# Eight filler matmuls in place of five ahead of a vision-transformer block's first projection

## The chip, the cores and the metric

The kernel runs on one NeuronCore of a Trainium2 chip. The metric is the device time of one execution in microseconds (us); lower is better. Besides timed runs there is one execution taken by the hardware profiler, and all rows below come from that one.

## The reference, cut to what matters

One block of a vision transformer, in fp32. 64 images of 64x64x3 are cut into 16 patches each (768 values per patch), every patch is projected to 192 values, and a bias and a position embedding are added. A class token is put in front, so an image has 17 tokens. Then attention with 12 heads of 16 values, and a feed-forward stage in which each token walks a binary tree of 21 nodes, ten steps deep:

```python
    h = _L0_tok_ref(x, L0_tok_W, L0_tok_b, L0_tok_pos_emb)          # patches @ W + b + pos_emb
    h = jnp.concatenate([jnp.broadcast_to(cls_tok, (h.shape[0], 1, h.shape[2])), h], axis=1)
    h = h + _L0_attn_ref(_layernorm(h, axis=-1), L0_attn_w_qkv, L0_attn_b_qkv, L0_attn_w_out, L0_attn_b_out)
    h = h + _L0_ffn_ref(_layernorm(h, axis=-1), L0_ffn_weights_in, L0_ffn_weights_out)
```

The change touches none of this: it concerns matmuls whose result nobody reads.

## The kernel before, in words

The 64 images are worked through in four steps of 16 images, so of 256 patch tokens (two tiles of 128). The patch projection of a step, `project_patches(s)`, contracts the 768 values in six chunks of 128 for each of the two tiles: 12 matmuls with 192 columns. In the trace an fp32 matmul stands as two records of each kind, so one projection is 24 `MATMUL` and 24 `LDWEIGHTS` records.

Every engine has its own program, written out by hand, and the engines meet at semaphores only. The order on TensorE (PE) is the list of calls at the end of the kernel. It begins so: wait until VectorE (DVE) has cleared a 128x128 tile `idle` (line 547), run the filler matmuls (line 866, the helper `idle_matmuls` at line 631, recorded at L633), then `project_patches(0)` (recorded at L646), `turn_biases()` (L656), `turn_cls()` (L663), `project_patches(1)` (L650), and from there the small weight products, the first step's attention, and so on. A filler multiplies the cleared tile by itself, 128 columns, into PSUM bank 2, and nothing reads it. It waits for nothing but `idle`.

What those first calls wait for:

- `project_patches(0)` waits for the tile `first`, which holds the projection's weights and the first step's patches side by side. It comes in four pieces (chunk 0; chunk 1; chunks 2 and 3; chunks 4 and 5), issued in turn on SP's queue (L188) and ScalarE's (ACT) queue (L353).
- `turn_biases()` turns the query and key biases into a row. It waits for `small` (SP, L189), which holds an identity matrix and the biases.
- `turn_cls()` transposes the normalised class token `hnc`, which DVE writes at L428.
- `project_patches(1)` waits for the second step's patches, `x_sb`, 768 KB on SP's queue (L190).

DVE adds the bias and position to the first projection's result at L432, for which it first needs `posbias` (L565), and that waits for a transfer `pos` on ACT's queue.

Of the kernel before, what the change touches and what calls it, by code (L numbers as in the profile page):

```python
# [30 lines left out]
E = D + NODES  # L31
VW = C + HC
TF = 32
WARM = 5
CONSTS = 12

def vit_block(nc, first_in, x_in, posb, w_qkv, w_out_in, bvo, cls_tok, w_node, small_in, out_patch, out_cls):
# [10 lines left out]
    with ctx:  # L49
# [580 lines left out]
        def _(pe):  # L630
            def idle_matmuls(n):
                for _ in range(n):
                    pe.matmul(idleB[:, 0:P], idle[:], idle[:], start=True, stop=True)  # L633

            def project_patches(s):
                if s:
                    pe.wait_ge(in_x[s], 16)
                if s == 2:
                    pe.wait_ge(h_added, 1)
                if s == 0:  # L640
                    for k in range(KC):
                        for i, (a, b) in enumerate(FIRST):
                            if a == k:
                                pe.wait_ge(in_first[i], 16)
                        for t in range(2):
                            last = pe.matmul(embedB[s][:, t], patches[s][:, k, t * P:(t + 1) * P], wtok[:, k], start=(k == 0), stop=(k == KC - 1))  # L646
                else:
                    for t in range(2):
                        for k in range(KC):
                            last = pe.matmul(embedB[s][:, t], patches[s][:, k, t * P:(t + 1) * P], wtok[:, k], start=(k == 0), stop=(k == KC - 1))  # L650
                last.then_inc(pe_h, 1)
# [213 lines left out]
            pe.wait_ge(idle_set, 1)  # L865
            idle_matmuls(WARM)
            project_patches(0)
# [112 lines left out]
```

## Time and profile before

| | us |
|---|---|
| timed runs (2), median | 93.46 |
| timed runs, lowest and highest | 93.35, 93.56 |
| profiled execution, its own time | 90.64 |
| its span, first to last instruction | 88.6 |
| PE busy | 74.8 (84%) |
| DVE busy | 49.4 (56%) |
| ACT busy | 32.6 (37%) |
| mean granted TensorE clock | 0.944 |

The profiled execution's own time is 2.04 us above its span and 2.82 us below the median of the timed runs. PE is matmul, PEld is the weight load, which can lie beside a matmul. Times in the rows count from the span's start. A matmul's row begins when it is issued and overlaps with the next one, so what a series of matmuls takes is read from the distance of its ends, not from the sum of durations.
### The profile page before, as it was taken

To read this page: it belongs to the slowest core of one execution; us is meant where nothing else is said; L and a number is where in the kernel's file an instruction comes from. 1 tells how busy PE (TensorE), PEld (TensorE's weight loads), DVE (VectorE), ACT (ScalarE), POOL (GpSimd) and SP (SyncE) were. 2 spreads that over 40 slices of the span, in tenths; PEclk is the share of its full clock that TensorE was granted. 3 is DMA by queue.
4 is the path that set the end of the run, shared out by engine and by line. 5 is a ranking of instruction groups with operands and counts; after the bars stand their busy time and mean duration, and the time that the engine had idled before them with its cause. 6 is when DMAs were issued, how large, how long until landed. Compare 5 with 4: busy or idle time off the path is not lost.

```text
span 88.6 us, 2446 instructions
## 1 busy us (share of the span) xinstructions
PE 74.8 (84%) x993; PEld 63.5 (72%) x993; DVE 49.4 (56%) x152; ACT 32.6 (37%) x89; POOL 13.6 (15%) x26
## 2 busy tenths in 40 slices
PE   5799999999999998999996999975389996960540
PEld 5699599798988997889984898765367785730210
DVE  4502585661527645858300959095975675889530
ACT  0500210437500855170838526554094462031100
POOL 7980304302000303000000003000030000303000
PEclk9999999999999999999999999999965999999555
DMA  1999999400012152012344145302430000000333
GB/s 24 361 326 335 312 282 416 139 0 19 6 27 74 18 56 19 0 31 65 29 45 80 35 44 52 86 3 28 36 32 7 0 0 0 7 0 0 153 114 111
DMA packets 18030, 7.47 MB, mean 84 GB/s; under 512 B 15746, under 2 KB 17124, under 8 KB 18020
## 3 DMA queue, kind: packets, MB, share of 16 engines
q1 hardware_dynamic: 17508, 6.29, 29.4%
q10 hardware_dynamic: 512, 1.03, 3.6%
q8 instruction: 8, 0.13, 0.6%
q14 instruction: 2, 0.02, 0.1%
HBM read 5.67 MB, written 1.65 MB: 83 GB/s over the span
## 4 chain that ended last, share of the span: by engine, by line
PE 59%; DMA 15%; DVE 10%; SPq 7%; ACT 3%; issue 2%; DVEq 0%
PE ps L650 14%; DMA x_sb<-x_in 10%; PE ps L801 8%; PE ps L728 6%; PE ps L714 6%; PE ps L828 5%; PE ps L763 4%; PE ps L776 4%; SPq L219 3%; PE ps L816 3%; PE ps L740 3%; DMA vd<-v_scratch 3%; DMA v_scratch<-v_sb 2%; DVE dif L483 2%; DVE smax L480 2%
## 5 line engine op out<-in xcount | busy, mean ns | idle before, releaser
L650 PE MATMUL ps<-first,x_sb 128*128 128x192 f32 x72 | 12.3, 327 | 0.1
L650 PEld LDWEIGHTS ps<-first,x_sb 128*128 128x128 f32 x72 | 11.8, 190 | 0.4 <-DMA x_sb<-x_in 0.3
L801 PE MATMUL ps<-vd,pT 102*32 102x102 f32 x256 | 8.3, 278 | 1.3 <-DMA vd<-v_scratch 0.8
L250 POOL TENSOR_TENSOR rstd<-ve,mhalf 128x2 f32<-128x2 f32 (+1 forms) x4 | 2.9, 735 | 42.2 <-DVE ve L422 42.2
L801 PEld LDWEIGHTS ps<-vd,pT 102*32 102x32 f32 x256 | 6.3, 120 | 3.1 <-issue 1.6
L489 DVE RECIPROCAL rinv<-ps 128x24 f32<-128x24 f32 x8 | 2.5, 307 | 10.1 <-PE ps L801 10.1
L728 PE MATMUL ps<-hnT,wqk 96*128 96x256 f32 (+3 forms) x32 | 7.7, 382 | 0.0
L332 ACT ACTIVATE pT<-ps 102x512 f32<-102x512 f32 x7 | 4.1, 597 | 8.3 <-PE ps L776 8.3
L776 PE MATMUL ps<-small,ex 128*102 128x128 f32 x32 | 5.2, 294 | 2.2 <-DVE dif L483 2.2
L714 PE MATMUL ps<-wvx,hnT 96*128 96x213 f32 (+1 forms) x32 | 6.9, 356 | 0.0
L828 PE MATMUL ps<-wox,oT 96*128 96x213 f32 (+1 forms) x32 | 6.8, 353 | 0.0
L313 ACT ACTIVATE kdb<-ps,small 64x256 f32<-64x256 f32 x16 | 6.2, 465 | 1.2 <-PE ps L728 1.1
L241 POOL TENSOR_TENSOR rstd<-ve,mhalf 128x2 f32<-128x2 f32 (+1 forms) x5 | 3.3, 670 | 21.2 <-DVE ve L422 21.2
L480 DVE TENSOR_REDUCE smax<-ps 128x48 f32<-128x816 f32 x4 | 4.0, 1008 | 4.3 <-PE ps L763 4.3
L337 ACT ACTIVATE oT<-ps 96x256 f32<-96x256 f32 x8 | 4.9, 607 | 4.2 <-PE ps L816 4.2
L325 ACT ACTIVATE ex<-dif 128x408 f32<-128x408 f32 x8 | 3.9, 542 | 6.7 <-DVE dif L483 6.7
L728 PEld LDWEIGHTS ps<-hnT,wqk 96*128 96x128 f32 (+1 forms) x32 | 5.8, 189 | 0.8
L714 PEld LDWEIGHTS ps<-wvx,hnT 96*128 96x128 f32 (+1 forms) x32 | 5.5, 189 | 0.8 <-issue 0.5
L776 PEld LDWEIGHTS ps<-small,ex 128*102 128x102 f32 x32 | 3.8, 137 | 3.3 <-issue 3.0
L646 PE MATMUL ps<-first 128*128 128x192 f32 x24 | 5.6, 405 | 0.5 <-DMA first<-first_in 0.5
L828 PEld LDWEIGHTS ps<-wox,oT 96*128 96x128 f32 (+1 forms) x32 | 5.5, 190 | 0.6 <-issue 0.5
L646 PEld LDWEIGHTS ps<-first 128*128 128x128 f32 x24 | 5.3, 248 | 0.8 <-DMA first<-first_in 0.8
(106 smaller groups left out, 127.0 us busy)
## 6 DMA issues: line engine op xcount, KB each, us to landing
x_sb<-x_in SPq DMA_DIRECT2D x3, 768.0 KB, 9.8
v_scratch<-v_sb SPq DMA_DIRECT2D x16, 48.0 KB
vd<-v_scratch SPq DMA_DIRECT2D x24, 32.0 KB, 2.6
first<-first_in ACTq DMA_DIRECT2D x1, 448.0 KB, 5.3
first<-first_in SPq DMA_DIRECT2D x1, 448.0 KB, 4.9
out_patch<-fin SPq DMA_DIRECT2D x1, 384.0 KB, 2.4
out_patch<-fin SPq DMA_DIRECT2D x2, 192.0 KB, 2.1
pos<-posb ACTq DMA_DIRECT2D x1, 288.0 KB, 8.9
```

The source lines that it names most:

```text
L313: sc.activation(patch_places(kdb[:, s, n]), by_image(qbB[64:P, 0:TOK]), ACT.Copy, scale=mask[0:64, n:n + 1])
L325: sc.activation(ex[:, i].rearrange("p (g c) (h k) -> p g (c h k)", g=2, k=NT).rearrange("p g (q r) -> p g q r", q=Q), shifted[:, 2 * i:2 * ...
L332: sc.activation(pT[:, i], pTB[i][0:KR].rearrange("p (g q) -> p g q", g=4), ACT.Copy).then_inc(pT_copied, 1)
L337: sc.activation(oT[0:C, :, s, :, 8 * i:8 * i + 8].rearrange("p c n b -> p c b n"), src[:, :, :, 1:NT], ACT.Copy)
L480: after(dve.tensor_reduce(out=smax[:].rearrange("p (q h) -> p q h", q=Q), in_=scores, axis=AX.X, op=ALU.max))
L646: last = pe.matmul(embedB[s][:, t], patches[s][:, k, t * P:(t + 1) * P], wtok[:, k], start=(k == 0), stop=(k == KC - 1))
L650: last = pe.matmul(embedB[s][:, t], patches[s][:, k, t * P:(t + 1) * P], wtok[:, k], start=(k == 0), stop=(k == KC - 1))
L714: last = pe.matmul(valB[:, t], hnT[0:C + c, c, tokens(s) + t * P:tokens(s) + (t + 1) * P], wvx[0:C + c, c], start=(c == 0), stop=(c == 1))
L728: last = pe.matmul(dst[:, 0:n], wqk[0:C + c, c, col * P:(col + 1) * P], hnT[0:C + c, c, tokens(s):tokens(s) + n], start=(c == 0), stop=(c ...
L776: last = pe.transpose(pTB[i][0:KR, g * P:(g + 1) * P], ex[:, i, g], ident[:])
L801: last = pe.matmul(attB[i][32 * j:32 * j + 32, 2 * g + c], pT[:, i, 2 * g + c, 32 * j:32 * j + 32], vd[:, s % 2, c, 8 * i + 4 * g + j], st ...
L828: last = pe.matmul(outB[:, t], oT[0:C + c, c, s, 8 * t:8 * t + 8].rearrange("p n b -> p (n b)"), wox[0:C + c, c], start=(c == 0), stop=(c ...
```

## The change

The constant that counts the fillers goes from 5 to 8. It is used in one place, line 866. Nothing else is different: no wait, no transfer and no other engine's program.

```diff
@@ -31,7 +31,7 @@
 E = D + NODES
 VW = C + HC
 TF = 32
-WARM = 5
+WARM = 8
 CONSTS = 12
```

## Rows read from the trace of the kernel before

**Rows 1.** Page, chain that ended last: shares of the span by engine and by line.

```profile
PE 59%; DMA 15%; DVE 10%; SPq 7%; ACT 3%; issue 2%; DVEq 0%
PE ps L650 14%; DMA x_sb<-x_in 10%; PE ps L801 8%; PE ps L728 6%; PE ps L714 6%; PE ps L828 5%; PE ps L763 4%; PE ps L776 4%; SPq L219 3%; PE ps L816 3%; PE ps L740 3%; DMA vd<-v_scratch 3%; DMA v_scratch<-v_sb 2%; DVE dif L483 2%; DVE smax L480 2%
```

**Rows 2.** The same chain in order of time: start, length, what.

```profile
2.07 0.04 issue
2.12 8.77 DMA x_sb<-x_in
10.88 0.04 issue
10.93 4.17 PE ps L650 x24
15.10 0.34 PE ps L671 x4
...
21.74 3.90 PE ps L650 x24
```

**Rows 3.** Timeline, 0 to 14 us: start, length, engine, line, what, idle before and its releaser.

```profile
1.05 2.50 PE L633 MATMUL ps<-idle 128*128 128x128 f32 x10 [1.05 <-DVE idle L547]
...
4.09 5.32 PEld L646 LDWEIGHTS ps<-first 128*128 128x128 f32 x24 [0.83 <-DMA first<-first_in]
4.09 5.61 PE L646 MATMUL ps<-first 128*128 128x192 f32 x24 [0.54 <-DMA first<-first_in]
...
9.62 0.37 DVE L428 TENSOR_SCALAR hnc<-hx,mv,rstd 64x192 f32<-64x192 f32 x1 [0.74 <-POOL rstd L241]
9.63 0.30 PEld L656 LDWEIGHTS ps<-small 128*1 128x1 f32 x4 [0.23 <-issue]
...
10.47 0.17 PEld L663 LDWEIGHTS ps<-small,hnc 64*96 64x96 f32 x2
10.47 0.31 PE L663 MATMUL ps<-small,hnc 64*96 64x64 f32 x2
...
10.93 3.22 PEld L650 LDWEIGHTS ps<-first,x_sb 128*128 128x128 f32 x20 [0.29 <-DMA x_sb<-x_in]
...
11.18 0.56 DVE L565 TENSOR_TENSOR posbias<-pos 128x384 f32<-128x384 f32 x1 [0.24 <-DMA pos<-posb]
11.77 0.56 DVE L432 TENSOR_TENSOR hx<-ps,posbias 128x384 f32<-128x384 f32 x1
```

**Rows 4.** Line 633, the fillers: durations shortest/median/longest, first and last start.

```profile
L633 PE MATMUL ps<-idle x10: 421/421/582, 1.1 to 3.1; 128*128 128x128 f32 x10
```

**Rows 5.** Line 646, the first projection: whole, then 4.6 to 6.9, then 7.1 to 9.7.

```profile
L646 PE MATMUL ps<-first x24: 325/326/689, 4.1 to 9.4; 128*128 128x192 f32 x24
...
L646 PE MATMUL ps<-first x9: 451/527/689, 4.1 to 6.8; 128*128 128x192 f32 x9
...
L646 PE MATMUL ps<-first x16: 325/326/451, 6.8 to 9.4; 128*128 128x192 f32 x16
```

**Rows 6.** Line 776, 128-column transposes: 63.8 to 64.4, then 66.2 to 66.6.

```profile
L776 PE MATMUL ps<-small,ex x7: 272/273/273, 63.6 to 64.2; 128*102 128x128 f32 x7
...
L776 PE MATMUL ps<-small,ex x3: 421/421/454, 66.0 to 66.4; 128*102 128x128 f32 x3
```

**Rows 7.** Windows: stretch, length, busy (records) of PE, PEld, DVE, ACT, POOL; PEclk; DMA share, GB/s.

```profile
3.56:4.09 0.53, 0.00 (x0) 0.00 (x1) 0.15 (x2) 0.53 (x1) 0.53 (x2) 1.00 1.02 413
4.09:7.05 2.96, 2.96 (x9) 2.96 (x10) 0.00 (x0) 0.04 (x1) 2.17 (x1) 1.00 1.01 329
...
61.67:65.08 3.41, 1.40 (x24) 1.18 (x28) 3.20 (x13) 0.99 (x3) 0.70 (x1) 1.00 0.42 38
65.08:68.49 3.41, 3.41 (x64) 2.49 (x52) 2.12 (x7) 2.44 (x5) 0.00 (x0) 0.50 0.13 14
```

**Rows 8.** Lines 188, 353 and 189, pieces of `first` and `small`: issue, first and last; to landing.

```profile
L188 SPq DMA_DIRECT2D first<-first_in x2: 392/404/417, 0.7 to 1.2; - x2
...
DMA to landing us min/median/max: 3.3/4.1/4.9
L353 ACTq DMA_DIRECT2D first<-first_in x2: 407/432/456, 0.7 to 1.2; - x2
...
DMA to landing us min/median/max: 3.5/4.4/5.3
L189 SPq DMA_DIRECT2D small<-small_in x1: 432/432/432, 1.6 to 1.6; - x1
...
DMA to landing us min/median/max: 6.2/6.2/6.2
```

## The prediction, made before the run

> **What bounds the kernel now.** I read the chain of waits first, because a filler can matter only if the chain passes through it. By share it is mostly PE, with 15% of transfers, and the largest transfer is `x_sb`, 10% of the span [rows 1]. In order of time that transfer is the chain's whole beginning: it is issued at 2.12, lands at 10.88, and the second projection starts on PE at 10.93 [rows 2]. Neither the fillers (L633) nor the first projection (L646) is in the chain. From 10.93 on it runs through PE. So the question for this change is one: is PE still at the door when `x_sb` lands, at 10.88, and at full clock?
>
> Then the timeline of the first 14 us, to see what PE does before that door [rows 3]. The five fillers (ten records) begin at 1.05 and last 2.50 us, to 3.55. PE is idle for 0.54 us until the first piece of `first` lands, the first projection runs from 4.09 to 9.70, then come the bias turn (L656) and the class-token turn (L663). The last weight load of that turn ends at 10.47 + 0.17 = 10.64; PE's loader is then idle for 0.29 us, released by `x_sb`. The slack is therefore 10.88 - 10.64 = 0.24 us.
>
> Last, the clock. The projection's records fall in two kinds: around 527 ns until about 6.8 and 326 ns after [rows 5]. The fillers take 421 ns [rows 4]; 128-column transposes take 273 ns in a stretch granted 1.00 and 421 ns in the one granted 0.50, the lower of the two levels, 1.2 GHz [rows 6, 7]. So the fillers and the first third of the projection ran at 1.2 GHz, and the rest at 2.4 GHz. Nine of the projection's records fall in the stretch to 7.05 [rows 7], and the ninth is the one of 451 ns that stands between the two kinds: the clock rose near 7.05, after the fillers, a gap of 0.54 us and 3 us of unbroken projection.
>
> **The change, part by part.** It adds three matmuls, six records, at the end of the fillers. No wait, transfer or other engine is touched.
>
> *The fillers.* Ten records end at 3.55 and the first one at 1.05 + 0.58 = 1.63 [rows 3, 4]; nine steps between, so (3.55 - 1.63) / 9 = 0.213 us a step at the lower clock. Sixteen records end at 1.63 + 15 x 0.213 = 4.83. The six added ones cost 6 x 0.213 = 1.28 us, of which 0.54 lie in the idle gap.
>
> *The first projection.* At the lower clock a step of 192 columns is 0.213 x 192 / 128 = 0.320 us; at the higher one it is 3.90 / 24 = 0.1625 us, from the third projection [rows 2]. Before, its first record ended at 4.09 + 0.69 = 4.78 [rows 3, 5]. After, it streams in behind the last filler and ends at 4.83 + 0.32 = 5.15: 0.37 us later, less than the overlap suggests because the 0.69 us of a record that starts from idle is paid already. If the clock rises at the same 7.05, the projection is behind by 0.37 / 0.320 = 1.2 steps there and makes them up at 0.1625: it ends 0.19 us later, at 9.89.
>
> *What is queued behind.* The bias turn's `small` landed at 1.64 + 6.2 = 7.8 [rows 8] and `hnc` is ready at 9.62 + 0.37 = 9.99 [rows 3], so both turns move by the same 0.19, and the last load ends at 10.83, still 0.05 before `x_sb`. The second projection starts at 10.93 as before. DVE adds the first result at 11.77, released by `posbias` (11.18 + 0.56 = 11.74) and not by the projection, which is done nearly 2 us earlier [rows 3]. Nothing else reads what moved. If the cover were gone, the whole 0.19 would show, and 0.37 with no help from the clock.
>
> *Sum.* 0 us on the path. Bounds: no row shows when the clock rises with eight fillers, nor how the time of its rise varies. If it rises no sooner than the end of the first projection, the whole 0.37 us passes on, less 0.24 of slack: +0.13 in this execution, and +0.37 where the slack is gone already. If it rises sooner, the first projection ends sooner, and the path still waits for `x_sb`: 0. I take 0, since the slack is a row of this very stretch. Against the profiled execution's 90.64 that is 90.6; the median of the timed runs stands 2.82 us above it, and I put the sum on the median: 93.46 + 0 = 93.5.
>
> **The rivals.**
>
> *Faster: the clock is late in the timed runs, and the fillers mend it.* The row shows the clock rising only after about 3 us without a gap, not over the broken 1.05 to 4.09 [rows 3, 7]. The Trainium skill, "TensorE: Matmul & The Clock Gate", Part 1, says that the low clock is the default, that sustained activity releases it, and that the moment is not tied to the kernel's start and varies between runs; by that rule closing the gap would bring the rise forward. The trace agrees with its first half; one execution cannot show the variation. As a mechanism here: if the clock rises at time t instead of 7.05, the first projection ends (t - 7.05) x (1 - 0.1625 / 0.320) = 0.49 us later for each us. From t = 7.05 + 0.24 / 0.49 = 7.5 on it delays the second projection. With t at 10.3 that is 0.49 x 3.25 - 0.24 = 1.35 us; an unbroken series of fillers and projection that raises the clock by about 7 gives this back: 93.46 - 1.35 = 92.1. For it: the timed runs are 2.82 us slower than the profiled one, and a late clock would explain part of this. Against it: the two timed runs agree to 0.2 us, which a drifting rise would not give unless it is hidden. A full 2.82 us would need t = 7.05 + (2.82 + 0.24) / 0.49 = 13.3, after six more us of unbroken work.
>
> *Slower, a little: late clock, and the fillers do not mend it.* Then the slack is gone and the fillers' 0.37 us lies on the path: 93.8.
>
> *Slower: the clock rises early and falls again before the second projection.* If it rose by 4.6, the projection would be held by its pieces: the later ones land at 1.2 + 4.9 = 6.1 and 1.2 + 5.3 = 6.5 [rows 8]; sixteen steps from 6.1 end at 8.7, against 9.63 now. The bias turn would be over near 9.6 and PE would be idle until `hnc` at 9.99, then again until 10.88: about 1 us idle of the last 2.3. If that drops the clock, the second projection starts at 1.2 GHz. A low stretch like that of 65.08 to 68.49 [rows 7] takes 3.41 us for what takes 3.41 x 0.1625 / 0.320 = 1.73, so it costs 1.68: 95.1. It decides only if the fall comes after 10.88, when PE is the path. Against it: ahead of the one mid-kernel fall PE was busy for 1.40 us of 3.41 [rows 7], far sparser than this stretch would be, and the rise would have to move by over 2 us first.
>
> *The change does nothing that it says.* The fillers are plain instructions behind a wait that is long met, so they will run; I give this no chance of its own.
>
> **How the numbers follow.** No change on the path: 0.66, with 93.2 to 93.8 as its own range from the spread of the timed runs, 0.1 to either side, doubled for another session, and the 0.13 above. Faster by a mended clock: 0.18, from 93.2 down to 92.1, and beyond that only if the clock were later than 10.3: 0.06 of it beyond 2%. Slower a little: 0.10, to 93.9. Slower by a fall of the clock: 0.06, up to 95.1 and slightly beyond, 0.03 of it past 2%. A change of 2% (1.87 us, to 91.6 or 95.3) is about what a measurement of this kernel can tell from none. So faster 0.06, same 0.91, slower 0.03. The range takes in the faster rival to its price and the small slower one, and leaves out the fall: 92.1 to 94.2.
>
> **What would show each step.** In the changed kernel's trace: sixteen L633 records from 1.05 to about 4.83 with a median near 421 ns, fewer if the clock rises among them; the first L646 record right behind, no idle before it; the last L646 record at about 9.9 (near 8.7 if the clock rose early); L650 starting at 10.9 with its idle released by `x_sb`, and 4.17 us long. The forecast is wrong if L650's first projection starts noticeably after `x_sb` lands, if its records are near 527 ns, or if the times move by more than 0.5 us while those rows stay as they are; then the difference lies in a stretch that I hold untouched.

## The result: faster, by 0.5 to 2.4%

In the first comparison the changed kernel took 90.95 us in the median (90.25 to 93.19, 11 runs) and the kernel before 93.04 us (92.44 to 94.83, 10 runs): ratio 0.976, 95% interval 0.971 to 0.982. The same two kernels were compared twice more, on two different chips: 92.27 against 92.71 us, ratio 0.995 (0.990 to 1.000), and 91.66 against 93.73 us, ratio 0.990 (0.981 to 0.998). The ratios leave out the executions that are over 1.5% above their kernel's fastest, among them some with a late rise of the clock; the medians hold all. Two of the three intervals lie below 1 and the third ends at it, so the sign is all but settled; the size is not.

| | before | after |
|---|---|---|
| median of the first comparison, us | 93.04 | 90.95 |
| profiled execution, its own time, us | 90.64 | 92.36 |
| its span, us | 88.6 | 90.2 |
| mean granted clock | 0.944 | 0.926 |

The two profiled executions stand the wrong way round: of the 83 timed executions of that kernel beside which the others were measured (90.3 to 97.1, mean 93.2) only one is faster than the one of before, while the one of after is slower than its median. What the change did is seen in the start all the same. The timeline of the kernel after, to 14 us, columns as in [rows 3]:

```profile
1.05 3.78 PE L633 MATMUL ps<-idle 128*128 128x128 f32 x16 [1.05 <-DVE idle L547]
...
4.62 1.74 PE L646 MATMUL ps<-first 128*128 128x192 f32 x8
...
6.52 2.87 PE L646 MATMUL ps<-first 128*128 128x192 f32 x16 [0.16 <-DMA first<-first_in]
...
10.15 0.31 PE L663 MATMUL ps<-small,hnc 64*96 64x64 f32 x2
...
11.67 2.54 PE L650 MATMUL ps<-first,x_sb 128*128 128x192 f32 x14 [1.20 <-DMA x_sb<-x_in]
```

Lines 633 and 646 of the same kernel, durations as in [rows 4, 5]:

```profile
L633 PE MATMUL ps<-idle x16: 421/421/579, 1.1 to 4.4; 128*128 128x128 f32 x16
...
L646 PE MATMUL ps<-first x24: 326/326/527, 4.6 to 9.1; 128*128 128x192 f32 x24
```

The sixteen filler records end at 4.83, the first projection follows without the idle 0.54 us of [rows 3], and its median record is 326 ns: the clock was up (the granted clock's first record is at 5.17, against 7.05 before) after two or three records. The projection then even waits for its later pieces (6.52) and is done by 9.39, 0.3 us before [rows 3]. It does not help this execution: `x_sb` landed at 11.62, not 10.88, and PE stands idle for 1.20 us until then. The chain of waits of the kernel after, columns as in [rows 2]:

```profile
2.12 9.51 DMA x_sb<-x_in
11.62 0.04 issue
11.67 4.17 PE ps L650 x24
...
57.15 1.20 PE ps L763 x79
...
75.48 0.45 PE ps L816 x4
```

The last two places in the chain of the kernel before:

```profile
56.43 1.20 PE ps L763 x76
...
73.88 0.45 PE ps L816 x4
```

Two steps make the 1.6 us by which this span is longer. `x_sb` costs 0.74, which is carried unchanged to the third step's scores (57.15, against 56.43 before). The rest arises between there and 75.48 (73.88 before), where the clock stood low for 6.83 us in place of the 3.41 of [rows 7]. Windows of the kernel after, columns as there:

```profile
63.20:70.03 6.83, 5.78 (x76) 4.62 (x76) 4.65 (x18) 3.54 (x6) 0.69 (x1) 0.50 0.18 18
```

So one profile of each kernel can hide the change: the rise of the clock, its fall and the landing of `x_sb` all vary between executions, and the fillers were added for the first. Whether they act on the fall too is not known: in seven of the nine traces of the whole kernel without later fillers the clock fell 58.03 us after it had risen (63.20 - 5.17 here, 65.08 - 7.05 before), so an earlier rise went with an earlier fall.

### The profile page after: what moved, and what is told of

The parts are those of the page before. It is cut to its first block, busy times and chain, and to the rows that moved or that the text cites. A ratio compares the mean times of both kernels' runs of the same rounds, so it can differ in the third digit from the quotient of the medians.

```text
span 90.2 us, 2458 instructions
## 1 busy us (share of the span) xinstructions
PE 76.0 (84%) x999; PEld 64.6 (72%) x999; DVE 49.4 (55%) x152; ACT 32.7 (36%) x89; POOL 13.6 (15%) x26
## 4 chain that ended last, share of the span: by engine, by line
PE 60%; DMA 16%; DVE 10%; SPq 7%; ACT 2%; issue 2%; DVEq 0%
PE ps L650 13%; DMA x_sb<-x_in 11%; PE ps L801 8%; PE ps L728 6%; PE ps L714 5%; PE ps L828 5%; PE ps L776 5%; PE ps L763 4%; SPq L219 3%; PE ps L816 3%; DMA vd<-v_scratch 3%; PE ps L740 3%; DMA v_scratch<-v_sb 2%; DVE smax L480 2%; DVE dif L483 2%; PE ps L862 2%
## 5 line engine op out<-in xcount | busy, mean ns | idle before, releaser
L650 PE MATMUL ps<-first,x_sb 128*128 128x192 f32 x72 | 12.3, 327 | 1.2 <-DMA x_sb<-x_in 1.2
L650 PEld LDWEIGHTS ps<-first,x_sb 128*128 128x128 f32 x72 | 11.8, 190 | 1.5 <-DMA x_sb<-x_in 1.3
L776 PE MATMUL ps<-small,ex 128*102 128x128 f32 x32 | 6.1, 331 | 2.2 <-DVE dif L483 2.2
L776 PEld LDWEIGHTS ps<-small,ex 128*102 128x102 f32 x32 | 4.5, 156 | 3.2 <-issue 2.9
L763 PE MATMUL ps<-kda,qa 64*32 64x68 f32 x256 | 5.0, 225 | 0.6 <-DVE dif L483 0.6
L763 PEld LDWEIGHTS ps<-kda,qa 64*32 64x32 f32 x256 | 4.1, 105 | 1.6 <-issue 1.6
```

Of the source, the lines that this page charges most:

```text
L763: last = pe.matmul(scB[32 * j:32 * j + 32, q, g * QH * NT:(g + 1) * QH * NT], queries_at[base:base + 64, s, a:a + 32], keys_at[base:base + ...
L776: last = pe.transpose(pTB[i][0:KR, g * P:(g + 1) * P], ex[:, i, g], ident[:])
```

## The experiments

**Where the usual time of before goes.** The kernel before, run again.

> The kernel before, unchanged, to see in another execution where its typical 93.0 us go. Late rise: L646 records at 527 ns until well after 7.5 us, L650 starting one to two us after x_sb lands, and some 92.5 to 93.5 us. Late fall: the start looks as in the first trace (L646 at the low clock until about 7, L650 at x_sb's landing) and the difference of some 2 us lies behind 58 us, as a longer stretch at PEclk 0.50. Late transfer: x_sb lands over 1 us later than 10.88. Ratio to the kernel before 1.00 in any case.

93.47 us against 92.55 (ratio 1.003, 0.995 to 1.010). The two are the same kernel, so medians of 12 and 23 executions can lie 0.9 us apart for no reason. This execution took 93.98 us. Its start, on the timeline and then in the durations of line 646 and the landing of `x_sb`:

```profile
4.28 7.10 PE L646 MATMUL ps<-first 128*128 128x192 f32 x24 [0.73 <-DMA first<-first_in]
...
12.15 0.32 PE L663 MATMUL ps<-small,hnc 64*96 64x64 f32 x2
12.40 2.38 PE L650 MATMUL ps<-first,x_sb 128*128 128x192 f32 x13
```

```profile
L646 PE MATMUL ps<-first x24: 326/527/689, 4.3 to 11.1; 128*128 128x192 f32 x24
...
L190 SPq DMA_DIRECT2D x_sb<-x_in x1: 432/432/432, 2.1 to 2.1; - x1
...
DMA to landing us min/median/max: 9.2/9.2/9.2
```

The median record is now the one at 1.2 GHz. The projection takes 7.10 us in place of 5.61, and L650 starts at 12.40 with no idle time before it, 1.10 us after `x_sb` landed (2.12 + 9.2 = 11.3). The late rise is there, and on the path. The clock's fall is as in the kernel after: low from 64.89 to 71.72.

**How many fillers, and where.** Three edits of the start in the whole kernel: `WARM` is 0, in another kernel 6, and in a third it stays 5 and the clearing of `idle` moves behind five small constants:

```diff
-WARM = 5
+WARM = 0
```

```diff
-            dve.memset(idle[:], 0.0).then_inc(idle_set, 1)
-            dve.memset(hnT[C:C + 1, 1], 1.0).then_inc(consts_set, 1)
-            dve.memset(oT[C:C + 1, 1], 1.0).then_inc(consts_set, 1)
             dve.memset(oTc[C:C + 1, 1], 1.0).then_inc(consts_set, 1)
...
             dve.memset(meanw[:], 1.0 / D).then_inc(consts_set, 1)
+            dve.memset(idle[:], 0.0).then_inc(idle_set, 1)
+            dve.memset(hnT[C:C + 1, 1], 1.0).then_inc(consts_set, 1)
+            dve.memset(oT[C:C + 1, 1], 1.0).then_inc(consts_set, 1)
```

> No fillers at all; the first projection starts at 4.09 from idle. Late rise: the clock rises no sooner than with five fillers, so the time is that of the kernel before or up to 1 us more (92.5 to 94), with L650 behind x_sb's landing. Late fall: nothing changes ahead of 58 us that matters, ratio 1.00. If fillers only cost (they delay the first projection), it is as fast as the kernel with eight, near 91.

> Six fillers end at 1.63 + 11 x 0.213 = 3.97, so PE is idle for about 0.1 us ahead of the first projection in place of 0.54. If the gap decides, six do what eight do: 90.5 to 91.5, ratio 0.975 to 0.985. If the amount of filler work decides, it lies a third of the way: ratio about 0.992. If the fall late in the kernel decides and has nothing to do with the start: ratio 1.00.

> Five fillers as before, begun about 0.45 us later (VectorE clears the idle tile behind five small constants), so that they end at about 4.0 and the gap ahead of the first projection is nearly closed without a filler more. If the gap decides: as eight fillers, ratio 0.975 to 0.985. If the amount of filler work decides: ratio 1.00. If the late fall decides: ratio 1.00.

Against 92.55 us: none 93.20 (1.018, 1.008 to 1.028), six 91.79 (0.996, 0.989 to 1.002), five later 93.90 (1.014, 0.995 to 1.034). None is slower, which fits the late rise but does not show it: the mean granted clock of its executions was 0.924, against 0.933 with five, and since the time ahead of the rise counts as full there, longer low stretches alone could make the 0.65 us between the medians. Six and five-later are unclear; both miss the 0.975 to 0.985 that they should have had if the gap decides, but so do eight fillers themselves in two of their three comparisons. For five-later the trace says why its time is a poor measure of the start: L650 starts at 11.23, released by `x_sb`, but the clock fell twice on the way (0.925 in the mean of its executions). Windows of that kernel:

```profile
50.93:54.34 3.41, 3.41 (x30) 2.81 (x32) 1.49 (x2) 0.61 (x2) 0.00 (x0) 0.50 0.02 2
68.00:71.41 3.41, 3.41 (x64) 2.76 (x60) 2.25 (x8) 2.61 (x5) 0.16 (x1) 0.50 0.02 5
```

**Number or time of the fillers.**

```diff
-                    pe.matmul(idleB[:, 0:P], idle[:], idle[:], start=True, stop=True)
+                    pe.matmul(idleB[:, 0:80], idle[:], idle[:, 0:80], start=True, stop=True)
```

with eight of them.

> Eight fillers of 80 columns in place of five of 128: the same 640 columns, so PE is busy about as long (to 3.6) and idle about 0.5 us ahead of the first projection. If the gap (or the time filled) decides: as the kernel before, ratio 0.995 to 1.005, with traces in which the rise can come after 8. If the number of matmuls decides: as eight of 128, ratio 0.97 to 0.985.

92.20 against 92.71 us (0.990, 0.979 to 1.000). The expectation rested on a wrong figure: a filler of 80 columns is not shorter. Its timeline row, then its weight loads on line 633:

```profile
1.05 3.70 PE L633 MATMUL ps<-idle 128*128 128x80 f32 x16 [1.05 <-DVE idle L547]
```

```profile
L633 PEld LDWEIGHTS ps<-idle x16: 285/333/333, 1.0 to 4.2; 128*128 128x128 f32 x16
```

They end at 4.75, against 4.83 with 128 columns, so the gap was closed here too and the run tells nothing apart. The load of 128 columns, unchanged at 333 ns, fits as what paces a filler; it was not tried by itself.

**The same pair again**, twice, with the ratios told above, 0.995 and then 0.990:

> The changed kernel itself, against the kernel before on the same chip in many rounds. Late rise mended by the fillers: ratio 0.97 to 0.985, and in its trace the clock at 2.4 GHz (L646 records of 326 ns) by 7.2 at the latest, L650 released by x_sb. If the first comparison was a draw of luck on where the clock falls late in the kernel: ratio 0.99 to 1.00.

> The changed kernel a third time. From the start alone (five minus eight: 0.43 and 0.69 us): 0.4 to 0.7 us below the kernel before, ratio 0.992 to 0.996. If the first comparison was typical: 2 us, ratio 0.975 to 0.98.

By these expectations 0.995 is the answer of a first comparison that was a draw of luck, although the trace beside it has the early rise (5.75 us) and L650 released by `x_sb`; 0.990 lies between the two answers that were expected of it, and its interval (0.981 to 0.998) holds the first of them. So the 2.4% of the first comparison is not the typical size.

**The start alone.** All programs were cut behind the four patch projections:

```diff
             project_patches(1)
-            turn_wout()
...
             project_patches(2)
...
             project_patches(3)
-            turn_probs(0, 0)
...
```

and SP stores the sums once they are added. The transfers ahead are the same.

> The start alone: transfers, fillers, the four patch projections, the two turns and the additions as in the kernel before, then the sums are stored; attention, feed-forward and all that the clock's fall touches are left out, so its outputs are partial. Five fillers. From the first trace the last projection ends near 22.9 and the time is near 28 to 29 us. If the clock's rise comes late in many executions, its spans spread upward by up to 1.5 us and those with a late rise start L650 after x_sb lands.

> The same start alone with eight fillers. If the late rise is real and the fillers mend it: 0.4 to 1.0 us less than with five in the median, and no run with L650 later than x_sb. If eight fillers change nothing at the start: the same median within 0.15 us, and the spread in both comes from x_sb's landing.

> The same start alone without fillers. Late rise: as five or up to 0.5 us slower, since with none the clock has only the projection itself (from 4.1) to rise on. If fillers do nothing: equal to the others.

> The same start alone with twelve fillers, which end at 1.63 + 23 x 0.213 = 6.5 at the lower clock, or near 5.5 if it rises among them. The rise comes as early as with eight; the first projection starts 1 to 2 us later and ends at 9.5 to 10.5, so the class-token turn ends at 10.5 to 11.5. Expected 0 to 0.5 us above eight, below or equal to five.

> The start alone (outputs partial as above) with five fillers, once more, as the yardstick of this call: 31.3 us in the median, 30.7 to 32.2.

> The start alone with eight, beside five on the same chip. If the 0.4 us of the first call are the fillers' true worth: 0.25 to 0.6 us below five. If that was chance too: within 0.15 us.

> The start alone with six fillers, which end near 3.97. If the idle gap ahead of the first projection decides: as eight, where the first piece lands by 4.1 to 4.3; since it landed as late as 4.5 in the start with five, six may close too little then, and lie between. If only the amount of work decides: a third of the way from five to eight.

> The start alone with five fillers begun about 0.45 us later, so that they end at 4.0. If the gap decides: as six. If the amount of filler work decides: as five. The full kernel with this edit was slower in its median (93.9); if that came from the start, this is 1 us above five, and if it came from where the clock fell later in the kernel, it is not.

| start alone, median (lowest to highest), us | one chip | another chip |
|---|---|---|
| none | 31.29 (30.95 to 32.23) | |
| five | 31.33 (30.67 to 32.16) | 31.77 (31.07 to 32.18) |
| five, later | | 31.49 (31.28 to 31.80) |
| six | | 30.91 (30.23 to 32.14) |
| eight | 30.92 (30.46 to 31.12) | 31.05 (30.20 to 31.50) |
| twelve | 31.10 (30.63 to 31.63) | |

The 28 to 29 us expected of the start with five were too low. Eight fillers are worth 0.41 and 0.72 us here, with six executions of each on each chip; the means differ by 0.44 and 0.69, together 0.56 with a 95% interval of about 0.2 to 0.9. Five fillers are worth nothing against none (31.33 and 31.29). Timelines of the start alone with five, then eight, then six (L502 fillers, L515 first projection, L519 the second and those behind it):

```profile
1.05 2.50 PE L502 MATMUL ps<-idle 128*128 128x128 f32 x10 [1.05 <-DVE idle L472]
4.54 6.50 PE L515 MATMUL ps<-first 128*128 128x192 f32 x24 [0.99 <-DMA first<-first_in]
...
12.05 2.22 PE L519 MATMUL ps<-first,x_sb 128*128 128x192 f32 x12
```

```profile
1.05 3.78 PE L502 MATMUL ps<-idle 128*128 128x128 f32 x16 [1.05 <-DVE idle L472]
4.63 1.70 PE L515 MATMUL ps<-first 128*128 128x192 f32 x8
6.72 2.87 PE L515 MATMUL ps<-first 128*128 128x192 f32 x16 [0.40 <-DMA first<-first_in]
...
11.29 4.17 PE L519 MATMUL ps<-first,x_sb 128*128 128x192 f32 x24 [0.61 <-DMA x_sb<-x_in]
15.61 8.07 PE L519 MATMUL ps<-first,x_sb 128*128 128x192 f32 x48 [0.16 <-DMA x_sb<-x_in]
```

```profile
1.05 2.93 PE L502 MATMUL ps<-idle 128*128 128x128 f32 x12 [1.05 <-DVE idle L472]
4.60 7.14 PE L515 MATMUL ps<-first 128*128 128x192 f32 x24 [0.62 <-DMA first<-first_in]
...
12.76 1.57 PE L519 MATMUL ps<-first,x_sb 128*128 128x192 f32 x8
```

With eight PE waits for `x_sb`; with five and six in these executions `x_sb` waits for PE. The last line for eight shows that the start alone understates the gain: PE waits another 0.16 us there for the third projection's patches (0.25 and 0.27 in the two other traces with eight or twelve), while in the whole kernel other work fills that time and the third projection starts without a wait at 21.74 [rows 2]. With this added the gain is some 0.6 to 1.0 us, an estimate. The twenty profiled executions, sorted by the idle time ahead of the first projection:

| idle ahead of the first projection | traces | first record of the clock's rise, us | second projection starts behind `x_sb`'s landing by, us |
|---|---|---|---|
| none (eight or twelve fillers) | 9 | 4.46 to 6.67 | 0.04 in all nine |
| 0.20 to 0.43 (six; five later) | 3 | 6.50 to 6.93 | 0.04 in all three |
| 0.53 to 1.13 (five; six) | 6 | 7.05 to 10.69 | 0.04, 0.04, 0.70, 0.97, 1.10, 1.72 |
| no fillers | 2 | 8.06, 8.33 | 0.56, 0.69 |

Six fillers stand in two rows, since the first piece landed at 4.33 in one of their traces and at 4.56 in the other. The gap sorts the traces, as the theory that closing it brings the rise forward has it, and six fillers have both an early and the latest rise. But the second and the third row nearly touch (6.93 and 7.05), and within a row the rise moves by up to 3.6 us, so single traces do not settle gap against amount of filler work. Nor do the medians: five-later lies between five and eight, within their spread.

The landing of `x_sb` differs too: in the mean 11.38 us in the nine traces without a gap, 11.15 in the six with one, 10.88 in the two without fillers. So the second projection starts at 11.42 in the first group, 11.91 in the third and 11.50 in the fourth. Whether fillers delay the transfer or this is chance was not tried.

**The fall of the clock.** Fillers where PE waits for DVE's softmax shift, with five and with eight at the start:

```diff
             project_out(1)
+            idle_matmuls(3)
             scores(3)
+            idle_matmuls(9)
             turn_probs(2, 0)
```

> Five fillers at the start as before, and twelve more later: three ahead of scores(3) and nine behind it, where PE otherwise waits for DVE's softmax shift (59.1 to 59.9 and 61.2 to 63.4 in the first trace). If the spread of the times comes from the fall of the clock that follows these waits: the stretch of PEclk 0.50 near 65 is gone, ratio 0.975 to 0.985 and less spread. If the start decides alone: ratio 0.995 to 1.005, with the spread as before. If PE is not the path behind 64: no change although the fall is gone.

> Eight fillers at the start and the same twelve later. If start and fall are separate losses, their gains add: with 0.7 to 2 us from the start and 1.7 to 2.5 us from the fall, 88.5 to 90.5, ratio 0.955 to 0.975. If one of the two theories is empty, this is no faster than the better of the single changes.

Against 92.71 us: 90.89 with five (0.980, 0.972 to 0.988) and 90.94 with eight (0.982, 0.975 to 0.989). The page's row of the granted clock in 40 slices of the span, with five fillers at the start and twelve later, and then of the first trace of before, where it also drops in the 30th and 31st slice:

```profile
PEclk9999999999999999999999999999999999999555
```

```profile
PEclk9999999999999999999999999999965999999555
```

The fall near 65 is gone, and it was on the path: 1.8 us in the medians, 1.1 to 2.6 by the interval. That the start's gain adds to it is not shown: eight with the later fillers are no faster than five with them, which the second expectation named as the sign that one theory is empty. Six executions of each, from 89.82 to 94.06 and from 89.84 to 91.96, are too few to see the 0.6 us of the start.

**All three waits.** Eight at the start, twelve around the shift, and twelve in the wait for the last coefficients (the helper `idle_matmuls` now takes the place of the result as an argument):

```diff
             tree_out(1)
+            idle_matmuls(12, ps[:, 4, P:2 * P])
             turn_coef(2)
```

> Eight fillers at the start, the twelve around the softmax shift, and twelve more behind tree_out(1) into free columns of bank 4, where PE waits 2.76 us for the last coefficients. The clock should no longer fall near 82; the last transpose takes 0.27 in place of 0.45 us and the six tree records about 1.1 in place of 1.85: 0.7 to 0.9 us below the kernel with eight and twelve, so 90.0 to 90.3, ratio 0.965 to 0.975. If the stretch behind 82 hangs on DVE and the store alone: as that kernel, 0.98.

89.26 us (88.28 to 89.99) against 93.73: ratio 0.960 (0.948 to 0.971), the fastest version; eight at the start and nothing more took 91.66 on the same chip. It was not run beside the kernel with eight and twelve, so the expected 0.7 to 0.9 us for the tail is not measured by itself. The tail on PE, first without the last twelve (the kernel with eight and twelve), then with them:

```profile
82.82 0.45 PE L844 MATMUL ps<-small,coef 128*96 128x128 f32 x1 [2.76 <-DVE coef L538]
83.63 1.84 PE L862 MATMUL ps<-wn,cT 32*128 32x192 f32 x6 [0.36 <-ACT cT L350]
```

```profile
80.31 2.94 PE L633 MATMUL ps<-idle 128*128 128x128 f32 x24
83.14 0.31 PE L844 MATMUL ps<-small,coef 128*96 128x128 f32 x1
83.81 1.06 PE L862 MATMUL ps<-wn,cT 32*128 32x192 f32 x6 [0.36 <-ACT cT L350]
```

The transpose takes 0.31 in place of 0.45 us and the tree's six records 1.06 in place of 1.84, as expected. The fillers now end into the transpose with no idle time between them, so twelve may be one or two too many here; ten were not tried.

## Why the prediction was wrong, point by point

- *What bounds the start* was right for the execution that it was read from, and for every trace without an idle gap: there the second projection starts 0.04 us after `x_sb` lands. With a gap of 0.53 us or more it was wrong in four traces of six: the second projection came 0.70 to 1.72 us after the landing, so the path ran through the first projection.
- *The fillers* were right to the hundredth: sixteen records, 421 ns, ending at 4.83, the first projection right behind.
- *The first projection's end* was forecast at 9.89 for a rise at an unmoved 7.05, and at 8.7 for an early rise. The clock rose at 5.17; the projection was held by a piece until 6.52, not 6.1, and ended at 9.39.
- *The sum is the step that failed*: "I take 0, since the slack is a row of this very stretch." It put the late rise of the clock at nothing. The slack of 0.24 us and the rise at 7.05 were rows of one execution, and that was one of the fastest of its kernel. In the five traces with five fillers begun at 1.05 the second projection was late by 0.04, 1.10, 0.04, 0.97 and 0.70 us, 0.57 in the mean. Nine traces without a gap have 0.04. The start alone puts the fillers' worth at 0.41 and 0.72 us, not 0, and some 0.2 us more are hidden there behind the next transfer. This step does not make up the whole miss: a forecast with it would have been about 92.5 to 92.9, still above the 90.95 of the first comparison. Another 0.4 us is the base, two executions at 93.46 where the ten have 93.04.
- *The faster rival* was the true one in its mechanism as far as the traces go: a late clock, mended by more fillers, with its two runs' agreement as the argument against it. That argument was worth little: 83 executions spread over 6.8 us. Its price for a rise at 10.3 was 1.35 us; the execution that rose at 10.28 lost 1.10. The Trainium skill, "TensorE: Matmul & The Clock Gate", Part 1, had said that the moment is not tied to the kernel's start; here it lay between 7.05 and 10.28 us in the five traces with five fillers. The 2.82 us between the profiled execution and the median should have been taken as a sign that the profile was not typical.
- *The slower rival*, a fall of the clock before the second projection, did not come: PE stood idle for 1.20 us ahead of L650 in the kernel after and the records stayed at 326 ns.
- *What stays open* is the size in the whole kernel. The medians differ by 2.1, 0.4 and 2.1 us, and the start explains some 0.6 to 1.0. The fall, which moves the time by some 1.8 us when it is taken away, explains little of the rest where it can be checked. The mean granted clock of the executions shows the low stretches only: 0.931 with five and 0.936 with eight in the third comparison, 0.929 and 0.931 in the second, which is 1.2 and 0.4 us less at the low clock. As a step takes about twice as long there (0.320 against 0.1625 us), that is at most 0.6 and 0.2 us, an estimate. For the first comparison the clocks of before are not on record. What makes the rest of the 2.1 is not known; the 0.9 us between two medians of the same kernel says that chance can make some of it.

## What to carry to other kernels

Ask of a profiled execution first how it stands to the timed ones; where it lies at their edge, a slack of a few tenths read from it is no slack. Where PE waits early for a transfer, fill the time up to its latest landing, not to the one in the trace: here fillers that overran the landing by 0.2 to 0.8 us were cheaper than a gap. Then look for the other waits of PE ahead of dense work: here they held more than the start (on one chip 0.960 for all three waits against 0.990 for the start).

## What the runs showed that was not expected

The same transfers land at different times: the first piece of `first` between 4.05 and 4.65 us, `x_sb` between 10.79 and 11.66, over twenty traces. A filler of 80 columns takes as long as one of 128 (3.70 against 3.78 us for sixteen records). And the clock fell behind PE waits of no more than 2.25 us, between which it still worked: 59.27 to 59.86 and 61.18 to 63.43 in the first trace, with the fall at 65.08.
